# Fused FFN, DeltaNet and FFN layers: the softmax shift carried in channel 0 of keys and queries, and the output mask chain at the end of its iteration

**Trace summary.** How to read it: one execution, slowest core, us unless ns; L and a number is a source line. 1 busy time by engine, 2 the same in 40 slices (tenths; PEclk the granted TensorE clock), 3 DMA queues, 4 the chain that set the end, 5 groups by cost and what they waited for, 6 DMA issues and landing times.

```text
span 1249.4 us, 32014 instructions
## 1 busy us (share of the span) xinstructions
PE 1085.1 (87%) x13914; PEld 832.7 (67%) x13914; DVE 815.5 (65%) x1474; ACT 537.8 (43%) x1088; POOL 270.9 (22%) x273
## 2 busy tenths in 40 slices
PE   5788989898998985788898987888989898898985
PEld 4666767676676764677777766666767676676763
DVE  5877767786877732566666664676857786876721
ACT  3344454554544443233333331345454554454442
POOL 6212122223132112111111101112222213122111
PEclk8799989998998998899999996898989998998988
DMA  3000000000000000000000000000000000000001
GB/s 97 1 1 6 1 6 2 5 2 5 6 1 6 2 6 6 1 3 3 3 3 3 3 3 1 2 1 6 2 5 2 6 4 3 6 2 6 2 5 39
DMA packets 12457, 8.23 MB, mean 7 GB/s; under 512 B 2976, under 2 KB 12320, under 8 KB 12320
## 3 DMA queue, kind: packets, MB, share of 16 engines
q1 hardware_dynamic: 11504, 5.79, 1.7%
q10 hardware_dynamic: 816, 0.39, 0.1%
HBM read 3.04 MB, written 1.05 MB: 3 GB/s over the span
## 4 chain that ended last, share of the span: by engine, by line
PE 60%; DVE 24%; issue 9%; POOL 3%; ACT 2%; DMA 1%; SPq 0%; DVEq 0%; POOLq 0%; ACTq 0%
PE bank L1220 7%; PE bank L1367 6%; DVE negm L886 6%; PE bank L1255 5%; DVE pvT L874 5%; PE bank L1196 4%; PE bank L1204 4%; PE bank L1205 3%; PE bank L1207 3%; PE bank L1206 3%; PE bank L1225 3%; DVE qkl L880 3%; PE bank L1180 3%; PE bank L1284 2%; PE bank L1187 2%
## 5 line engine op out<-in xcount | busy, mean ns | idle before, releaser
L1001 ACT ACTIVATE PT<-bank 128x512 f32<-128x512 f32 x256 | 153.1, 599 | 118.2 <-PE bank L1207 116.6
L886 DVE TENSOR_REDUCE negm<-bank 128x2 f32<-128x512 f32 x256 | 165.4, 692 | 47.4 <-PE bank L1196 47.3
L880 DVE TENSOR_TENSOR qkl<-bank,qkh 128x512 fp32r<-128x512 f32 x128 | 88.3, 689 | 116.8 <-ACT qkh L1014 116.3
L659 POOL TENSOR_TENSOR bdo<-maskP,own 128x512 f32<-128x512 f32 x64 | 102.2, 1625 | 264.5 <-DMA maskP<-maskT 264.5
L652 POOL TENSOR_TENSOR bdv<-mixT,own_half 128x512 f32<-128x512 f32 x64 | 84.4, 1349 | 266.0 <-DVE mixT L870 266.0
L1014 ACT ACTIVATE qkh<-bank 128x512 fp32r<-128x512 f32 x128 | 76.5, 598 | 140.0 <-PE bank L1189 136.5
L1220 PE MATMUL bank<-PT,v 128*32 128x256 f32 x2048 | 123.8, 382 | 1.6 <-ACT PT L1001 1.6
L1196 PE MATMUL bank<-xTh,qkh 128*128 128x256 f32 x512 | 101.8, 313 | 22.3 <-DVE negm L886 21.2
L1204 PE MATMUL bank<-qkh,keyh 128*128 128x512 f32 x256 | 118.7, 464 | 0.0
L1196 PEld LDWEIGHTS bank<-xTh,qkh 128*128 128x128 f32 x512 | 78.1, 199 | 50.3 <-issue 37.3
L1284 PE MATMUL bank<-bdo,aT 128*64 128x64 f32 x1024 | 49.9, 270 | 69.2 <-issue 52.2
(11 more groups left out here) (218 smaller groups left out, 2070.0 us busy)
## 6 DMA issues: line engine op xcount, KB each, us to landing
maskP<-maskT SPq DMA_DIRECT2D x64, 32.0 KB, 1.9
x<-L_attn_hidden_states SPq DMA_DIRECT2D x1, 896.0 KB, 8.8
out<-x SPq DMA_DIRECT2D x1, 896.0 KB, 4.8
bdv<-L_ffn_Wq SPq DMA_DIRECT2D x1, 512.0 KB, 5.0
bdv<-L_ffn_Wk SPq DMA_DIRECT2D x1, 512.0 KB, 7.2
bdv<-L_ffn_Wv ACTq DMA_DIRECT2D x1, 256.0 KB, 5.8
bdv<-L_ffn_Wo SPq DMA_DIRECT2D x1, 256.0 KB, 7.7
x<-L_attn_hidden_states SPq DMA_DIRECT2D x1, 128.0 KB, 2.7
```

The costliest lines, as they stand in the source:

```text
L659: pool.tensor_tensor(bdo[:, j:j + 8, :, :], maskP[:, :, j:j + 8].rearrange("p e l -> p l e").unsqueeze(2).to_broadcast([P, 8, 8, E]), own4 ...
L880: dve.tensor_tensor(qkl[:, c, :, :], bank[b][:, :].rearrange("p (a t) -> p a t", a=2), qkh[:, c, :, :].bitcast(F32), ALU.subtract).then_in ...
L886: dve.tensor_reduce(negm[:, :, h], bank[b][:, :].rearrange("p (n j) -> p n j", n=NT), X, ALU.max, negate=True).then_inc(free[b], 1)
L1001: act.activation(PT[:, slot:slot + 2, t, :], read(f"ST{c}{t}")[:, :].rearrange("p (a i) -> p a i", a=2), ACT.Exp, scale=DH ** -0.5).then_i ...
```

**Old kernel.**

| what | value |
|---|---|
| time, median of 3 runs | 1258.22 us (1256.47 to 1261.33) |
| time of the profiled execution | 1251.16 us |
| its span | 1249.4 us |
| granted TensorE clock, mean | 0.929 of full speed |
| TensorE matmul busy | 1085.1 us (87%) |
| TensorE weight load busy (overlaps) | 832.7 us (67%) |
| VectorE busy | 815.5 us (65%) |
| ScalarE busy | 537.8 us (43%) |
| GpSimd busy | 270.9 us (22%) |
| chain that ended last | TensorE 60%, VectorE 24%, issue 9% |

**Computes.**

```python
def _L0_ffn_ref(x, Wq, Wk, Wv, Ws, Wd, Wo):        # x is normalized over its 128 channels
    q = einsum('btc,hdc->bhtd', x, Wq)              # H = 16 heads, DH = 64
    k = einsum('btc,hdc->bhtd', x, Wk)
    gate_v = einsum('btc,hec->bthe', x, Ws)         # E = 8 experts, K = 2
    ...                                             # top two, sigmoid weights: mix_v
    proj_v = einsum('btc,edc->bted', x, Wv)
    v = einsum('bthe,bted->bhtd', mix_v, proj_v)
    scores = einsum('bhid,bhjd->bhij', q * scale, k)
    probs = softmax(scores, axis=-1)
    attn = einsum('bhij,bhjd->bihd', probs, v)
    gate_o = einsum('btc,hec->bthe', x, Wd)
    _, sel_o = top_k(gate_o, K)
    mask_o = one_hot(sel_o, E).sum(axis=3)
    res = einsum('bthe,bthd,efd->bthf', mask_o, attn, Wo)
    return res.sum(axis=2)
```

**Patch.** The first channel of Wq, Wk, Ws, Wd and Wv is subtracted from all channels of the same row, which leaves every product with a zero-mean x as it was and makes channel 0 of the weights zero. Channel 0 of the transposed input is set to 1 (`xf`), and channel 0 of the queries is overwritten with the shift by DMA, so the fourth product of the scores and `sel` go. The maxima are transposed in two halves, `mT0` after the third `values` and `mT1` near the end; scores wait for the DMAs of their half. `denT` and `weights` move from the start of the next turn to the end of their own; GpSimd's step, now called `blocks`, stays at the start of the next.

```diff
-BETWEEN = {0: ["v", "denT", "weights", "keep"], 1: ["xT", "aT"], ...
+BETWEEN = {0: ["v", "blocks", "keep"], 1: ["xT", "aT"], ...
-         5: [("shift", 2), "pvT", ("qk", 5)], 6: [("shift", 4)],
-         7: [("shift", 6), "vmix1", "stats"], 8: ["vmix2", "mT", "vmix3", "normalize"]}
+         5: [("shift", 2), "pvT", ("qk", 5)], 6: ["mT0", ("shift", 4)],
+         7: [("shift", 6), "vmix1", "stats"], 8: ["vmix2", "mT1", "vmix3", "denT", "normalize", "weights"]}
...
+        xf = sb("xf", [P, NT, C])
-        nmT = sb("nmT", [P, 2, L], F32R)
+        nmT = sb("nmT", [NPAIR // 2, 2, 2, L], F32R)
...  # SyncE
+                        elif front is not None and what in ("mT0", "mT1"):
+                            half = int(what[2])
+                            moved(sp, jobs, what, i)
+                            for k in range(4):
+                                sp.dma_start(qkh[0:1, 4 * half + k, :, :].bitcast(F32), nmT[k:k + 1, half, :, :].bitcast(F32)).then_inc(nm_in[half], 16)
...  # GpSimd, constants
-                pool.memset(nmT[:, :, :].bitcast(F32), 0.0).then_inc(const_done, 1)
+                pool.memset(xf[:, :, 0:1], 1.0).then_inc(const_done, 1)
-                step.link(pool.memset(self_f[:, 0:NPAIR, :], 0.0))
-                step.link(pool.affine_select(out=self_f[:, 0:NPAIR, :], ...
...  # VectorE
+            def less_first_column(at, n, ready):
+                first = first_column[:, at:at + n]
+                step.link(dve.tensor_copy(first, wst[:, at:at + n, 0]))
+                dve.tensor_tensor(wst[:, at:at + n, :], wst[:, at:at + n, :], first.unsqueeze(2).to_broadcast([P, n, C]),
+                                  ALU.subtract).then_inc(ready, 1)
             def setup_first():
+                dve.wait_ge(Wg_in, 2 * 16)
+                less_first_column(20, 2, Wgv_ready)
+                dve.wait_ge(Wv_in, 16)
+                less_first_column(16, 4, Wgv_ready)
...
             def setup_rest():
-                dve.wait_ge(pool_step, POOL_STEPS)
-                dve.tensor_copy(sel[:, :, :], self_f[:, 0:NPAIR, :]).then_inc(sel_ready, 1)
+                dve.wait_ge(Wqk_in, 2 * 16)
+                less_first_column(0, 16, Wqk_ready)
...  # TensorE
                     def scores(c):
+                        pe.wait_ge(nm_in[c // 4], 4 * 16 * (attend + (phase * B + 1)))
...
-                            pe.matmul(o[:, :], keyl[:, tj], qh, start=False, stop=False)
-                            done(pe.matmul(o[:, :], sel[:, c, :], nmT[:, :, :].rearrange("p a i -> p (a i)"), start=False, stop=True),
-                                 f"ST{c}{t}")
+                            done(pe.matmul(o[:, :], keyl[:, tj], qh, start=False, stop=True), f"ST{c}{t}")
...
+                        elif what in ("mT0", "mT1"):
+                            half = int(what[2])
+                            o = out_of(what)
+                            all_moved(pe, jobs, [f"S{h}" for h in range(8 * half, 8 * half + 8)], i, but=jobs.bank(what))
                             for a in range(2):
                                 for t in range(NT):
                                     at = L * a + P * t
+                                    last = pe.transpose(o[0:NPAIR // 2, at:at + P], negm[:, t, 8 * half + a:8 * half + 8:2], ident[:, :])
+                            done(last, what)
```

More of the change, by code:

```diff
@@ L34 @@
 NEG_BIG = -3.0e38
-CONSTS, POOL_STEPS, MASKS = 16, 15, 1
+CONSTS, MASKS = 16, 1
 EPS = 1e-5
@@ L54 @@
 NG, GH = 4, 4
-BETWEEN = {0: ["v", "denT", "weights", "keep"], 1: ["xT", "aT"], 2: ["low", "gate", "pv0"], 3: [("qk", 0), "omix1"],
+BETWEEN = {0: ["v", "blocks", "keep"], 1: ["xT", "aT"], 2: ["low", "gate", "pv0"], 3: [("qk", 0), "omix1"],
            4: [("qk", 2)], 5: [("shift", 1), ("qk", 4)], 6: [("shift", 3), ("qk", 6)], 7: [("shift", 5), ("qk", 7), "vmix0"], 8: [("shift", 7)]}
@@ L58 @@
          4: [("shift", 0), ("top", 3), "mix", "res", ("qk", 3)],
-         5: [("shift", 2), "pvT", ("qk", 5)], 6: [("shift", 4)],
-         7: [("shift", 6), "vmix1", "stats"], 8: ["vmix2", "mT", "vmix3", "normalize"]}
-STAGE_OF = {"denT": "output", "weights": "output", "aT": "output", "res": "output", "keep": "attend", "hold": "attend", "v": "attend", "stats": "norm", "normalize": "norm"}
+         5: [("shift", 2), "pvT", ("qk", 5)], 6: ["mT0", ("shift", 4)],
+         7: [("shift", 6), "vmix1", "stats"], 8: ["vmix2", "mT1", "vmix3", "denT", "normalize", "weights"]}
+STAGE_OF = {"denT": "attend", "weights": "attend", "blocks": "output", "aT": "output", "res": "output", "keep": "attend", "hold": "attend", "v": "attend", "stats": "norm", "normalize": "norm"}
 STAGE_OF.update({f"omix{j}": "output" for j in range(2)})
@@ L73 @@
     name, c = what if isinstance(what, tuple) else (what, None)
-    if what == "mT":
-        FFN_BANKS[what] = [("mT", 2)]
+    if what in ("mT0", "mT1"):
+        FFN_BANKS[what] = [(what, 2)]
     elif what in ("xT", "gate", "pv0", "pv1", "res", "denT") or name == "qk" or name[1:4] == "mix":
@@ L212, in build @@
         self_f = sb("self_f", [P, H, P])
-        sel = sb("sel", [P, NPAIR, P], F32R)
         Gh = sb("Gh", [P, H, P], F32R)
@@ L233, in build @@
         xn = sb("xn", [P, NT, C])
+        xf = sb("xf", [P, NT, C])
+        first_column = sb("first_column", [P, 22])
         xT = sb("xT", [P, L])
@@ L375, in build @@
         dw_in = sem("dw_in")
-        sel_ready = sem("sel_ready")
+        Wgv_ready = sem("Wgv_ready")
+        Wqk_ready = sem("Wqk_ready")
+        nm_in = [sem(f"nm_in{half}") for half in range(2)]
         conv_ready = sem("conv_ready")
@@ L519, in turn_of @@
                 def turn_of(jobs, i, norm, front, attend, output, part=None):
[L520 to L526, removed]
+                    for stage, what in FFN_ORDER:
+                        if part is not None and what not in part:
+                            continue
+                        if attend is not None and what == "weights":
+                            n = attend + phase * B
+                            sp.wait_ge(maskT_ready, n + 1)
+                            if n:
+                                sp.wait_ge(bdo_ready, 4 * n)
+                            for j in range(GH):
+                                sp.dma_start(maskP[32 * j:32 * j + 32, :, :], maskT[j::GH, :, :]).then_inc(maskP_in, 16)
+                        elif front is not None and what in ("mT0", "mT1"):
[3 more added lines that the diff above has]
+                                sp.dma_start(qkh[0:1, 4 * half + k, :, :].bitcast(F32), nmT[k:k + 1, half, :, :].bitcast(F32)).then_inc(nm_in[half], 16)
                 return turn_of
@@ L570, in constants @@
                     step.link(pool.tensor_copy(own_half[r, :], own16[r, 0:4] if r.start == 0 else own16[r, 4:8]))
-                step.link(pool.memset(self_f[:, 0:NPAIR, :], 0.0))
-                step.link(pool.affine_select(out=self_f[:, 0:NPAIR, :], in_=self_f[:, 0:NPAIR, :], compare_op=ALU.not_equal,
-                                             fill=1.0, base=0, pattern=[[-1, NPAIR], [0, P]], channel_multiplier=1))
             def masks():
-                pool.wait_ge(sel_ready, 1)
                 pool.wait_ge(ident_ready, 1)
@@ L655, in turn_of @@
                                                        ALU.mult).then_inc(bdv_ready, 1)
-                        elif output is not None and what == "weights":
+                        elif output is not None and what == "blocks":
                             pool.wait_ge(maskP_in, 16 * GH * (output + (phase * B + 1)))
@@ L699, in layer_stats, with normalize @@
                 dve.tensor_tensor(vare[:, :], mv[:, :, 2], mv[:, :, 3], ALU.add).then_inc(var_ready, 1)
-            def normalize(i, ln):
+            def normalize(i, ln, to, first):
                 dve.wait_ge(rstd_ready, ln + 1)
                 for t in range(NT):
-                    dve.tensor_scalar(xn[:, t, :], x[:, bass.ds(i * NT + t, 1), :].rearrange("p a c -> p (a c)"),
+                    dve.tensor_scalar(to[:, t, first:C], x[:, bass.ds(i * NT + t, 1), first:C].rearrange("p a c -> p (a c)"),
                                       mean[:, t:t + 1], rstd[:, t:t + 1], ALU.subtract, ALU.mult).then_inc(xn_ready, 1)
@@ L722, in front_step @@
                     elif what == "normalize":
-                        normalize(front, front + B)
+                        normalize(front, front + B, xn, 0)
                     elif what == "conv3":
@@ L904, in front_step, with output_weights @@
                             head_max(2 * c + 1)
-                    def output_step(what):
[L907 to L918, removed]
+                    def output_weights():
+                        b = jobs.bank("denT")
+                        filled(dve, jobs, "denT", i)
+                        step.link(dve.reciprocal(rden[:, :].rearrange("p (n g j) -> p n g j", n=NT, g=NG),
```

(48 more changed lines are left out.)

**After the run.** Change in run time: -4.3%.

The changed kernel took 1204.03 us (median of 4 runs, 1195.12 to 1213.24) against 1257.35 us for the kernel before (1254.73 to 1261.33): a ratio of 0.957, with a 95% interval of 0.952 to 0.961. It is 53 us faster, half of what was forecast, and 16 us above the range. The longest of the four runs lies 1.5% above the shortest, counts as a run in the slow state and is in the median but not in the ratio.

A forecast was written before the change was run, and what follows sets the result against it. TensorE was taken to bound some 43 us of a 57.1 us FFN turn, VectorE about 14. 2.9 + 4.1 + 1.3 - 1.1 = 7.2 us, 101 over 14 turns, attention +6, setup -3: about 1154, taken as 1157 us (8 in 10: 1135 to 1188).

The forecast's parts named there:

- The stand before the expert products: Before omix0 TensorE stands still 4.07 us for GpSimd's blocks; with the weights made at the turn's end this wait goes.
- the low clock behind it: After that stand the expert values take 2.01 us instead of 0.86; 1.3 us a turn was put down for this.
- The hold at the first transpose: At mT0 TensorE waits for the eighth maximum, about half a microsecond; 1.1 us a turn together with the transposes.
- the transposes themselves: Transposing the maxima in two halves was to add 0.5 us a turn.
- The removed products: Fourth product of each score tile: 0.24 us each, about 12 of 16 a turn count where TensorE leads, worth 2.9 us.
- The weights fit into VectorE's idle time before v: At the turn's end, the weights (1.4 us) mostly fit in the 3.73 us that VectorE idles before v.
- Setup: The subtraction from the weights was to cost setup about 3 us.
- The strongest way to the other side: Shift DMAs or maxima before mT0 hold TensorE 8 us or more at each turn's start, ending near 1270 us; slower 0.03.

**Why the prediction was right in direction and wrong in size.**

The forecast was 1157 us, a gain of 100 us; the kernel took 1204 us, a gain of 53. The main cause of the gain is the moved mask chain: applied alone to the kernel before it gave 1180.33 us, 76 us off. The main cause of the shortfall is the place of the first transpose of the maxima: with that step alone put later in the turn, the changed kernel took 1170.75 us, 33 us less than it did, of which the profiled executions place 27 in the FFN passes.

- **The stand before the expert products goes (forecast 4.1 us a turn, and 1.3 us for the low clock behind it): right in sum.** TensorE had waited 52.2 us there in 14 turns, 3.7 us in the mean, where the forecast took the 4.1 us of one turn for all. With the move alone a full turn fell from 56.46 to 50.70 us, 5.8 us against the 5.4 forecast (which leaves some 2 us for the low clock behind it), and the granted clock of the FFN passes rose from 0.96 to 1.00. The Trainium skill, page "TensorE: Matmul & The Clock Gate", section "HAM oscillation — how this bites in real kernels", describes this pattern: TensorE waits, its clock falls, and the work behind the wait starts slow. The trace before agrees: the expert values behind the stand took 2.01 us, and 0.86 us elsewhere in the turn.
- **The hold at the first transpose (forecast 0.6 us a turn, beside 0.5 us for the transposes themselves): this is the step that failed.** The forecast read when VectorE ends the eighth maximum and when TensorE starts the next shift in the kernel before, and took the difference. For the maximum by itself this came out: TensorE stood 1.51 us before the transpose, and with the transpose put later it still stood 0.90 us before that shift, for the seventh, so 0.61 us are the hold for the eighth maximum. What was left out is what follows. ScalarE must copy the transposed maxima out of the bank that the next shift writes (0.60 us, for which TensorE stood another 0.77 us), and behind the two stands the clock fell in 7 of 14 turns (score products at 0.43 us instead of 0.23). Full turns in which it fell took 51.7 to 52.0 us, those in which it did not 50.2 to 51.0 us, and with the later transpose 49.1 us in the mean. Measured by the later transpose, with the transposes still there: 2.1 us a turn where 0.6 had been put down, and 27.2 us over both FFN passes and the last turn of the profiled executions.
- **The removed products (forecast 2.9 us a turn, as 12 of 16 lie where TensorE leads): too high.** Between the kernel with the move alone (50.70 us a turn) and the one that has the move, the shift in channel 0 and the late transpose (49.14 us) lie 1.6 us, about 2.1 us with the second set of transposes (0.5 us) added back. Which products count was read from the chain before; the change shifted that chain. VectorE's share of it is 39% after and 24% before, and from the reciprocal of the denominators to the first low part of the queries, 15 us a turn, TensorE only has to be in time. Products in front of a wait that VectorE or GpSimd ends give nothing: with the mask chain left at its old place the stand before the expert products rose from 52.2 to 58.0 us, and the kernel was 27 us slower than before, some 15 us of it outside the DeltaNet pass.
- **The weights fit into VectorE's idle time before v: only in part.** The idle time was there (3.41 us), but it ends when the denominators are transposed, so the weights (1.5 us) lie behind it, ahead of v. The sum did not suffer, since they had been behind v and ahead of the same steps before.
- **Setup (forecast 3 us): too low.** The first transpose of mix came at 42.4 and 42.2 us in two profiles, and at 33.9 and 36.3 us before: 6 to 9 us later. Some 3 us of it come early: TensorE's transpose of the first input comes at 12.11 us instead of 9.11, behind the transposes of the weights, which wait for VectorE's subtraction until 9.55 us. Then the subtraction from Wq and Wk stands in VectorE's queue behind the first six steps of the top-two search, and TensorE waits for it 3.14 us and then runs its products in 3.09 instead of 1.71 us. With that subtraction ahead of those steps the first transpose of mix came at 36.0 us.
- **The DeltaNet pass was taken as unchanged.** It was 18.2 us longer in the first pair of profiles and 2.1 us in the second, at granted clocks of 0.84 and 0.86 against 0.91 and 0.89. How much of this the change causes stays open: the same kernel profiled twice differed in this pass by 6 us (before the change) and by 10 us (after it).
- **The strongest way to the other side** was that the DMAs of the shift or the maxima hold TensorE at the start of the turn. No score product waited for the DMAs that bring the shift (they land 1.7 us after their issue, and before the scores of their half by several microseconds). The hold at the maxima was real, a quarter of the size that it would have needed.

What adds up for the profiled executions: the FFN passes and the last turn were forecast 107 us shorter and were 70.9 us shorter. 27.2 us of the missing 36 are the hold at the first transpose, against the 8 us or so that 0.6 us a turn had allowed for it. The removed products, short by 0.8 us a turn, make up some 11 us, and the 0.4 us a turn by which the move gave more than forecast takes about 5 us back. These come to some 25 us; the other 11 us, where the parts overlap or lie outside the full turns, are not placed.

**What to carry to other kernels.**

A removed instruction is worth its time only where no other engine ends the next wait: apply such a removal in thought to the chain of waits, and ask which wait it merely lengthens. When an in-order engine gets a small step that needs another engine's newest result, and a third engine's copy before the next one may start, count the whole chain of hand-overs and the slow clock behind it; put the step where the result is already old, with long work of its own behind it. Two independent changes are best timed apart: here one gave 76 us alone, and with the other alone the kernel was 27 us slower, though on top of the first, and with its transpose put later, it brought 10 us.

**What the runs showed of the hardware.**

VectorE's copy of the mask takes 0.25 us in the kernel before (median of 16) and 1.13 us in the changed kernel, with the same shape. It now falls together with GpSimd's blocks, which begin at 274.92 us in the turn shown, 0.4 us ahead of the copy:

```profile
L958 DVE COPY masko<-mask x16: 255/1133/1216, 71.8 to 1162.3; 128x256 f32<-128x256 f32 x16
```

```profile
274.92 5.59 POOL L666 TENSOR_TENSOR bdo<-maskP,own 128x512 f32<-128x512 f32 x4 [9.16 <-DMA maskP<-maskT]
```

The copy ends at 276.43 us, about one of GpSimd's four operations (1.4 us) after the first of them began. The Trainium skill, page "SBUF — State Buffer", section "Who interferes with whom", says that VectorE and GpSimd share one pair of ports, and that against a VectorE instruction in a two-port mode, which a copy can run in, whoever starts first holds it for the whole instruction. The trace agrees. The loss did not grow by the change: VectorE is busy for 282.0 and 281.7 us in the FFN passes before, and for 280.9 and 280.1 us after. Other steps had met the blocks before; one that takes 0.69 us elsewhere took 1.73 us beside them at 287.60 us.

The FFN passes repeat to within 1 us from profile to profile, the DeltaNet pass of the same kernel only to within 6 to 10 us. A difference of that size in this pass says nothing from one profile of each kernel.

Two short stands of TensorE, 1.51 and 0.77 us with 0.6 us of transposes between them, were enough for its clock to fall, but not each time: in 7 of 14 turns in the first profile of the changed kernel, in 7 of 14 in the second, and in 1 of 14 with the mask chain at its old place. Over the 8 us around the hold shown above the granted clock is 0.79, where 1.0 is 2.4 GHz and 0.5 is 1.2 GHz; over the same place with the later transpose it is 1.00.
